# A mixture-of-experts stage: row transposes moved between the halves of gate and up

## What was changed

Three engines get another order, and no instruction is added, removed or resized. On TensorE `gate_up` is now called once for each half, and `turn_x(i + 2)` stands between the two calls instead of behind both. On ScalarE the copy `take_x(i + 2)` moves from behind `unit(2i + 3)` to behind `unit(2i + 2)`, ahead of `high_half(2i + 2)`. On VectorE `collect(i)` and `low_half(2i + 3)` change places.

```diff
@@ scalar
             for i in range(NB):
                 if i + 1 < NB:
                     unit(2 * i + 2)
+                    if i + 2 < NB:
+                        take_x(i + 2)
                     high_half(2 * i + 2)
                     unit(2 * i + 3)
-                    if i + 2 < NB:
-                        take_x(i + 2)
                     high_half(2 * i + 3)
                 scale_y(i)
@@ vector
                     low_half(2 * i + 2)
                     take_share(i + 1)
                     unit(2 * i + 3)
+                collect(i)
+                if i + 1 < NB:
                     low_half(2 * i + 3)
-                collect(i)
@@ tensor
-            def gate_up(i):
+            def gate_up(i, half):
                 pe.wait_ge(xt_ok, i + 1)
-                for half in range(2):
-                    n = 2 * i + half
-                    for g, (mm, ok) in enumerate(((gate_mm, glu_ok), (up_mm, up_ok))):
...
+                n = 2 * i + half
+                for g, (mm, ok) in enumerate(((gate_mm, glu_ok), (up_mm, up_ok))):
...
-            gate_up(0)
+            gate_up(0, 0)
+            gate_up(0, 1)
...
             for i in range(NB):
                 if i + 1 < NB:
                     look_up(i + 1)
-                    gate_up(i + 1)
+                    gate_up(i + 1, 0)
                 if i + 2 < NB:
                     turn_x(i + 2)
+                if i + 1 < NB:
+                    gate_up(i + 1, 1)
                 down(i)
```

More of the change, by code:

```diff
@@ L1588, in turn_x @@
                 ins.then_inc(x_tr, 1)
-            def gate_up(i):
+            def gate_up(i, half):
                 pe.wait_ge(xt_ok, i + 1)
-                for half in range(2):
-                    n = 2 * i + half
-                    for g, (mm, ok) in enumerate(((gate_mm, glu_ok), (up_mm, up_ok))):
[L1595 to L1603, removed]
+                n = 2 * i + half
+                for g, (mm, ok) in enumerate(((gate_mm, glu_ok), (up_mm, up_ok))):
+                    need(pe, ok, n - 1)
+                    for q in range(2):
+                        for kd in range(KD):
+                            col = kd * 2 * I + g * I + (2 * half + q) * P
+                            for j, (wi, xi) in enumerate(WX):
+                                ins = pe.matmul(gu_ps[:, 2 * half + g, q * ROWS:(q + 1) * ROWS], weights(i, wi, slice(col, col + P)),
+                                                xt[:, i % 2, kd, xi, :], start=(j == 0 and kd == 0),
+                                                stop=(j == 2 and kd == KD - 1))
+                    ins.then_inc(mm, 1)
             def down(i):
```

## What the kernel has to compute

```
x = x + retention(layernorm(x), ctx)          # 16 heads of 16
x = x + fp8_linear(layernorm(x))
x = x + cross_attention(layernorm(x), ctx)
x = x + moe(layernorm(x))                     # 8 experts, top 4, I = 512

# moe, per token n and expert e
gate, up = split(x @ gate_up[e].T + bias)     # 512 and 512 columns
act = (clip(up, -7, 7) + 1) * min(gate, 7) * sigmoid(1.702 * gate)
y   = sum over the 4 chosen e of combine[n, e] * (act @ down[e].T + down_bias[e])
```

## Baseline

| | |
|---|---|
| runs before | 1019.78, 1029.71, 1035.69 us (median 1029.71) |
| the profiled execution, its own time | 1026.56 us |
| its span, first to last instruction | 1024.8 us |
| PE / PEld / DVE / ACT / POOL busy | 79% / 50% / 63% / 48% / 27% |
| granted TensorE clock, whole span | 0.887 of full speed |
| first matmul of `gate_up(2)` | at 663.36 us |
| first matmul of `gate_up(38)`, the last block | at 996.26 us |

### Profiler output for the unedited kernel

One profiled execution on the slowest core, in us unless ns is written; L12 is line 12 of the kernel. 1 busy time (PEld: TensorE's weight loads), 2 busy tenths in 40 slices (PEclk: granted clock), 3 DMA queues, 4 the chain that ended last, 5 costly groups with the idle time before them and its releaser, 6 DMA issues. The chain is left out here.

```text
span 1024.8 us, 18540 instructions
## 1 busy us (share of the span) xinstructions
PE 814.2 (79%) x6353; PEld 508.4 (50%) x6353; DVE 641.1 (63%) x1238; ACT 488.8 (48%) x950; POOL 281.7 (27%) x261
## 2 busy tenths in 40 slices
PE   0682676778858898887877988999899998999893
PEld 0342232333424343422322354778787887878782
DVE  4546566876687779677788328455555555555552
ACT  1210301455424654366577521466666666666662
POOL 5004003010211000000000002265556555655543
PEclk9895777679868999898696997899999999999997
DMA  7421461016111531034434113133333333333332
GB/s 270 123 60 64 132 167 43 32 54 159 66 50 47 159 75 48 23 106 159 139 125 155 33 41 104 34 55 58 59 64 59 56 57 64 61 56 60 59 43 31
DMA packets 72072, 83.22 MB, mean 81 GB/s; under 512 B 10288, under 2 KB 65200, under 8 KB 71856
## 3 DMA queue, kind: packets, MB, share of 16 engines
q1 hardware_dynamic: 57008, 61.25, 19.5%
q0 software_dynamic: 14976, 20.78, 12.7%
HBM read 52.71 MB, written 29.29 MB: 80 GB/s over the span
## 5 line engine op out<-in xcount | busy, mean ns | idle before, releaser
L1600 PE MATMUL gu_ps<-xt,w 128*128 128x256 f16 x1872 | 215.8, 276 | 29.1 <-ACT xt L1321 29.1
L1600 PEld LDWEIGHTS gu_ps<-xt,w 128*128 (+1 forms) x1872 | 181.7, 99 | 62.9 <-issue 39.5
L672 ACT ACTIVATE p<-st 128x512 f32<-128x512 f32 x256 | 138.7, 595 | 125.2 <-PE st L1156 124.8
L883 DVE TENSOR_REDUCE neg_max<-sc 128x2 f32<-128x1024 f32 x128 | 156.3, 1221 | 59.7 <-PE sc L1132 58.9
L1391 POOL DMA_INDIRECT out<-y,block_rows x78 | 125.1, 1604 | 139.7 <-ACT y L1351 118.6
L1614 PE MATMUL dn_ps<-w,h 128*128 (+1 forms) x936 | 108.6, 273 | 1.4 <-DVE h L1518 1.4
L1509 DVE TENSOR_SCALAR up<-up 128x512 f32<-128x512 f32 x78 | 42.6, 546 | 96.8 <-ACT up L1337 96.8
L1383 POOL DMA_INDIRECT gx<-xr_d,block_rows x78 | 86.0, 1102 | 53.1 <-DVE block_rows L1491 30.1
L1132 PE MATMUL sc<-kz,sq 48*128 48x512 f16 x256 | 63.2, 462 | 42.4 <-DVE neg_max L883 38.7
L1614 PEld LDWEIGHTS dn_ps<-w,h 128*128 128x128 f16 x936 | 89.9, 98 | 11.4 <-issue 1.6
L580 POOL COPY rden_rows<-rden 128x512 f32<-128x512 f32 x16 | 10.8, 677 | 266.8 <-DVE rden L904 266.8
(11 more groups left out here) (200 smaller groups left out, 1114.4 us busy)
## 6 DMA issues: line engine op xcount, KB each, us to landing
stack_d<-t SPq DMA_DIRECT2D x16, 256.0 KB, 2.6
raw<-in_gate_up_t SPq DMA_DIRECT2D x4, 1024.0 KB, 5.0
raw_next<-in_gate_up_t SPq DMA_DIRECT2D x4, 1024.0 KB, 5.6
sq<-stack_d SPq DMA_DIRECT2D x16, 192.0 KB, 3.6
kz<-stack_d SPq DMA_DIRECT2D x16, 192.0 KB, 4.6
sq<-stack_d SPq DMA_DIRECT2D x32, 96.0 KB, 3.2
kz<-stack_d SPq DMA_DIRECT2D x32, 96.0 KB, 3.2
ctx_pad<-in_ctx SPq DMA_DIRECT2D x4, 512.0 KB, 4.0
```

The costliest lines, as they stand in the source:

```text
L672: act.activation(p32[:, n // 2 % RING, 2 * (n % 2) + i, :], st[:, i, :], ACT.Exp, scale=QSCALE).then_inc(s_exp, 1)
L883: dve.tensor_reduce(neg_max[:, qt, :, pair], sc[:], AX.X, ALU.max, negate=True).then_inc(m_max, 1)
L1600: ins = pe.matmul(gu_ps[:, 2 * half + g, q * ROWS:(q + 1) * ROWS], weights(i, wi, slice(col, col + P)), xt[:, i % 2, kd, xi, :], start=(j ...
```

## Forecast, written ahead of the run

The prediction took a closed ScalarE and VectorE chain of 9.13 us a round as the bound. Rounds -33.4, first round +0.8 and end -2.0 gave -34.6 from 1026.56, so 992.0 profiled, 995 us by the median, range 986 to 1001.

## On the chip

New time over old: 0.9673, so faster.

The changed kernel takes **992.89 us** (median of 4 runs, 990.62 to 993.76) against 1029.24 us before (1019.78 to 1035.69 in 4 runs): a ratio of 0.9673, 95% interval 0.9606 to 0.9740. The forecast was 995 us, its own range 986 to 1001. The profiled execution took 993.0 us, with a span of 991.2 us.

A forecast was written before the change was run, and what follows sets the result against it.

The forecast's parts named there:

- VectorE's part: collect ahead of the low half: y_raw 1.39 us earlier, the ScalarE and VectorE chain 7.97 us a round instead of 9.13.
- low half 0.61: Step on VectorE behind y_raw: the low half was to start 0.61 us after it, on the way to the bias.
- TensorE's part: Transposes between the halves end 3.23 us into the round, so TensorE's 0.81 us wait goes in every round.
- ScalarE's copy at nothing: The 1.04 us copy ahead of the first high half fits ScalarE's 1.48 us idle time, so costs nothing.
- The new bound, 8.32: TensorE's own work of 8.32 us a round, at 0.109 a matmul, becomes the bound against the chain's 7.97.
- Rounds -33.4: The 36 rounds from gate_up(2) to gate_up(38) were to fall from 332.9 to 299.5 us.
- End -2.0: After the loop, an earlier last prod and y_raw were to save 2.2 us, less up to 0.5.
- First round +0.8: In the first round TensorE might wait 0 to 2 us for block 2's gather at turn_x(2).
- A: Rival, chance 0.17: the ScalarE and VectorE chain stays the bound at 8.35 to 8.6 us a round, 1006 us at 8.5.
- B: Rival, chance 0.08: TensorE pays for its loads of block numbers, up to +8.9 us, 1004 us.
- C: Rival, chance 0.09: no change, the copy doesn't fit ScalarE's hole and the round stays 9.13, 1026 to 1030 us.
- D: Rival, chance 0.03: slower, as TensorE never rests in the loop and its clock drops to the low level, from 1050 us up.

The follow-up runs named there:

- e1: Kernel before with only VectorE's reorder (collect ahead of the second low half), transposes and copy left in place: 989.68 us, ratio 0.9628.
- e2: Changed kernel with VectorE's old order put back, so only the transposes and the copy to xt move: 1030.37 us, ratio 1.0028.
- e4: Changed kernel with the copy to xt behind the first high half instead of ahead of it: 1010.17 us, ratio 0.9854.
- e5: The changed kernel run once more, side by side on one chip with the version that has only VectorE's part: 990.99 us, ratio 0.9669.
- e7: Changed kernel with TensorE loading one block number every round instead of six every sixth round: 988.96 us, ratio 0.9633.
- e3: Changed kernel with the transposes behind both halves again, ScalarE's copy staying early: 995.10 us, ratio 0.9702.
- e8: Changed kernel with, in the last round alone, block 37's down between the halves and its collect and scaling ahead of the last unit: 994.35 us, ratio 0.9700.

## Afterwards

### Why the prediction was right

- **The bound before.** A closed chain of ScalarE and VectorE of 9.13 us, and not TensorE's wait for the copy. Shown from both sides: e1 shortens the chain alone and has the whole gain, e2 moves only the transposes and the copy that TensorE waits for and has nothing.
- **VectorE's part.** y_raw was to come 1.39 us earlier, and the chain to become 7.97. y_raw waits for down (0.47 us in brackets), so it had that room. e4 puts the chain, with the faster clip, at 7.92; with the clip of the prediction that is 8.18, 0.2 above its 7.97. The step that is off is "low half 0.61" behind y_raw: it is 0.78, since the low half still waits for the high half. The forecast bore it, as 8.18 is still under 8.32.
- **TensorE's part.** The prediction counted the 0.81 us for it: "so the copy can be taken 4 us before its gate_up, and the 0.81 goes in every round". That attribution was wrong, and the sum did not show it. e1 needs no halves to lose the 0.81. I could have seen it: 2.78 + 3.56 + 0.71 + 1.04 puts the end of the copy in its old place at 8.09, under the 8.32.
- **ScalarE's copy at nothing.** Right: the high half still waits for prod. e4 is the price with the cover gone, 0.5 us a round.
- **The new bound, 8.32.** Measured 299.28/36 = 8.31. The matmul's 0.109 us held without a rest as it had with one. The Trainium skill's isolated gap in TensorE: Matmul & The Clock Gate, Back-to-back issue gap, agrees with it; its sustained figure, which would have made the chain the bound, does not.
- **The sum.** Rounds -33.4, measured -33.6. End -2.0, measured -2.4. First round +0.8, measured -0.95: turn_x(2) begins at 660.13 with no wait for its gather, whose second half was issued at 656.79, so gathers land in under 3.4 us (the changed kernel's list of DMAs has 2.9 as their median). This was the one term with the wrong sign. Only 0.38 of the 0.95 belongs to the change, the wait for the copy that is gone. In e5, the same kernel, the first round takes 10.64 us and not 10.07, because the 24 matmuls of its first half take 4.96 (649.38 to 654.34) and not 4.38 (655.75 to 660.13), at a granted clock of 0.52 and not 0.59. In all, the stage lost 37.0 us and not 34.6, and that the profiled time came out within 1 us of the 992.0 was luck: the part ahead of the loop happened to take 3.4 us longer, and the prediction had no term for it. Without it the time would have been 989.6, still in the range. e5 is the better test of the sum, 990.99 against 1025.88 of the kernel before beside it, 34.9 less.
- **The rivals.** A: the chain does cost some 0.2 us more than I added up, but it stays under 8.32, and the clip became faster, not slower. B: e7 shows loads that are hidden. C: e3. D: the clock in the loop is 1.00 at 100% busy. The argument against D, that the low level goes with rest and not with work, was weaker than I wrote it. The 7.73 us don't show it: in the kernel before, the granted clock was down to 0.57 from 650 to 652, and the transposes at 650.19 took 0.95 us and not 0.61, ahead of the wait of 1.20. What TensorE did just ahead of them, from 646.16 on, was 64 matmuls of 128x16 without a rest.

### What to carry to other kernels

A wait that names an instruction tells where the chain touches the waiting engine, not what makes the chain long. Add up both loops from start to start, the waiting engine's own work and the other engines' closed chain, and shorten the longer; moving the point at which they touch gives nothing as long as the chain is the longer, and room for later changes once it is not. In a chain over several engines look for an instruction that stands behind one that it does not need: here y_raw behind a low half that was wanted a whole round later. Then ask what the instruction that is moved back still waits for: here the high half, 0.17 us that the sum had left out.

### What the runs showed of the hardware

**A clip that starts in a certain part of a GpSimd DMA instruction is slow.** The same 128x512 instruction takes 0.43 us or up to 0.76. In the kernel before, 36 of 78 are slow, and each starts 0.59 to 0.69 us after the start of an indirect DMA instruction of GpSimd; in the changed kernel none is slow, and none starts between 0.41 and 0.89 us after one. In e3, where 15 are slow, they start 0.61 to 0.81 us after one, and there it is a gather and not a row addition. Over all twelve traces the 91 slow clips start 0.59 to 0.84 us after one, and no fast clip starts between 0.56 and 0.87. Before, then e1:

```profile
973.02 1.62 POOL L1391 DMA_INDIRECT out<-y,block_rows  x1 [2.84 <-ACT y L1351]
```

```profile
899.75 1.63 POOL L1391 DMA_INDIRECT out<-y,block_rows  x1 [1.95 <-ACT y L1351]
900.66 0.43 DVE L1509 TENSOR_SCALAR up<-up 128x512 f32<-128x512 f32 x1 [1.66 <-ACT up L1337]
```

Before, the clip of the earlier trace rows starts at 973.68, 0.66 after the row addition, and takes 0.69; in e1 it starts 0.91 after and takes 0.43, although the DMA instruction goes on for 0.72 more. The Trainium skill's SBUF — State Buffer, section SBUF: two separate sides, names an exclusive lock of the port pair that VectorE and GpSimd share, held for a whole instruction. The traces fit such a lock in part: the clips are slow beside a DMA instruction of GpSimd, but only in a stretch of about a quarter of a us, and not over the 1.6 us that the instruction lasts. No run here varied that offset by itself, so the lock as its cause is argued and not shown.

**Less work ahead of the last matmuls made them slower** (e8): behind 3.81 us of rest they ran at the low level of the clock, 0.50, and twelve of them took 1.26 us more.
